# Small vectors turned into columns by TensorE, and bias and weight loads cut into shorter lines

### What is the reference?

```python
x = x + attention(ln(x))        # softmax(q k^T * scale + bias) v @ proj_w + proj_b, 8 heads of 48
t = tokens(x)
h = gelu(quant(ln(t) @ sign(W1 - mean).T + b1))      # 384 -> 1536
t = t + quant(h @ sign(W2 - mean).T + b2)            # 1536 -> 384
# quant(a) = clip(a * 128 / (max|a| of the group + 1e-5), -128 + 1e-5, 128 - 1e-5)
# zero for images beyond the groups (the flag "live")
```

### Which lines change?

The vectors b1, proj_b, b2 and the q and k part of qkv_b (8 rows of two padded halves) are loaded as 26 rows of 128 floats into part of the bias buffer 1, with the flag as one more element. TensorE transposes them into a ring buffer in a new first step, "turn", ahead of the means; VectorE copies them to SBUF and makes the q and k bias from them. Bias pair 1 is loaded once that is done. Pairs 1 to 3 are loaded with each line cut into 4 segments of 952 floats, and W2 as 4 transfers of 384 columns.

```diff
+VECTORS = (FK, KC, KC, 16)
+ROWS = sum(VECTORS[:3]) + 8
+SEGS = (1, 4, 4, 4)
...
-FIRST = [("mean", 0, 0), ("mean", 0, 1), ("var", 0, 0), ("var", 0, 1), ("rstd", 0, 0), ("rstd", 0, 1)]
+FIRST = [("turn",), ("mean", 0, 0), ("mean", 0, 1), ("var", 0, 0), ("var", 0, 1), ("rstd", 0, 0), ("rstd", 0, 1)]
...
         for r in parts:
-            src = bass.AP(tab.tensor, tab.offset + 2 * p * PTS + r * PITCH, [[1, WD], [PTS, 2], [1, ROW]])
-            eng.dma_start(bias[r * WD:(r + 1) * WD, p % 2, :, :], src).then_inc(bias_in[p], 16)
+            for c in range(SEGS[p]):
+                n = ROW // SEGS[p]
+                src = bass.AP(tab.tensor, tab.offset + 2 * p * PTS + r * PITCH + c * n, [[1, WD], [PTS, 2], [1, n]])
+                eng.dma_start(bias[r * WD:(r + 1) * WD, p % 2, :, c * n:(c + 1) * n], src).then_inc(bias_in[p], 16)
...
-                sp.dma_start(raw[i], (W1, W2)[i].rearrange("(k p) n -> p k n", p=P)).then_inc(raw_in[i], 16)
+                src = (W1, W2)[i].rearrange("(k p) n -> p k n", p=P)
+                for c in range(cols[i] // C):
+                    at = slice(c * C, (c + 1) * C)
+                    sp.dma_start(raw[i][:, :, at], src[:, :, at]).then_inc(raw_in[i], 16)
...
-            for hh in range(2):
-                at = qkv_b[hh * D:hh * D + 1]
-                sp.dma_start(qkb_in[SEAT * hh:SEAT * hh + D, :],
-                             bass.AP(at.tensor, at.offset, [[1, D], [2 * D, 2 * PAIRS]])).then_inc(S["qkb_in_s"], 16)
+            at = 0
+            for n, vector in zip(VECTORS, (b1, proj_b, b2)):
+                sp.dma_start(vectors[at:at + n, :], vector.rearrange("(k p) -> k p", p=P)).then_inc(S["vec_in"], 16)
+                at += n
+            sp.dma_start(vectors[at:at + 2 * PAIRS, :].rearrange("c (h d) -> c h d", d=SEAT)[:, :, 0:D],
+                         qkv_b[0:2 * C].rearrange("(c h d) -> c h d", h=2, d=D)).then_inc(S["vec_in"], 16)
+            sp.dma_start(live_row, live_in).then_inc(S["vec_in"], 16)
...
             load_bias(sp, 0, range(RT // 2))
+
+            read(sp, ("turn",))
             load_bias(sp, 1, range(RT))
-        with nc.allow_non_contiguous_dma(reason="biases by partition"):
-            sp.dma_start(pb[:, :], proj_b.rearrange("(k p) -> p k", p=P)).then_inc(S["late_in"], 16)
-            sp.dma_start(b1s[:, :], b1.rearrange("(k p) -> p k", p=P)).then_inc(S["late_in"], 16)
-            sp.dma_start(b2s[:, :], b2.rearrange("(k p) -> p k", p=P)).then_inc(S["late_in"], 16)
-            sp.dma_start(flag[:, :], live_in.to_broadcast([P, 1])).then_inc(S["flag_in"], 16)
...
+        def turn_vectors():
+
+            buf, done = taken(pe, ("turn",))
+            pe.wait_ge(S["vec_in"], 80)
+            pe.wait_ge(S["masks"], 2)
+            nc.tensor.transpose(buf[:, 0:ROWS], vectors, ident[0:ROWS, 0:ROWS])
+            nc.tensor.matmul(buf[:, ROWS:ROWS + 1], live_row.to_broadcast([1, P]), ident[0:1, 0:1], start=True, stop=True)\
+                .then_inc(done, 1)
...
         lift(slice(0, 2 * C), KC)
-        dve.wait_ge(S["qkb_in_s"], 32)
+        buf, done = filled(dve, ("turn",))
+        nc.vector.tensor_copy(cols_in[:, :], buf[:, 0:ROWS + 1]).then_inc(S["cols_ready"], 1)
         dve.wait_ge(S["masks"], 7)
-        nc.vector.tensor_scalar(qkb_in[:, :], qkb_in[:, :], WS, None, ALU.mult).then_inc(S["qkb_ready"], 1)
+        nc.vector.scalar_tensor_tensor(out=qkb[:, :], in0=buf[:, ROWS - 2 * PAIRS:ROWS], scalar=WS, in1=qkb_cs[:, :],
+                                       op0=ALU.mult, op1=ALU.add).then_inc(done, 1)
         for f in range(2):
             inverse(0, f)
-        dve.wait_ge(S["qkb_ready"], 1)
-        nc.vector.tensor_tensor(qkb[:, :], qkb_in[:, :], qkb_cs[:, :], ALU.add).then_inc(S["qkb_ready"], 1)
```

More of the change, by code:

```diff
@@ L150, in bank_of @@
     return at if n < len(PIECES) - 1 else slice(at.start - HALF, at.stop - HALF)
-WITH_TILE = ("qkh", "v", "m", "ct", "s", "rb", "gsum", "lot", "pa", "pb", "mean", "var", "rstd", "ot", "fa", "fb", "gam")
+WITH_TILE = ("turn", "qkh", "v", "m", "ct", "s", "rb", "gsum", "lot", "pa", "pb", "mean", "var", "rstd", "ot", "fa", "fb", "gam")
 def ring_places():
@@ L213, in program @@
     rc, sums = (sbuf(n, [P, 2, HT2]) for n in ("rc", "sums"))
[L214 to L217, removed]
+    qkb, qkb_cs = (sbuf(n, [P, 2 * PAIRS]) for n in ("qkb", "qkb_cs"))
+    cols_in = sbuf("cols_in", [P, ROWS + 1])
+    b1s, pb, b2s = (cols_in[:, at:at + n] for at, n in ((0, FK), (FK, KC), (FK + KC, KC)))
+    flag = cols_in[:, ROWS:ROWS + 1]
+    hi, lo = (sbuf(n, [P, 1]) for n in ("hi", "lo"))
     am = sbuf("am", [P, 2, 2 * FK + 1])
@@ L262, in program @@
     w2p = small[0:MH, 8:8 + 2 * 32].rearrange("p (a n) -> p a n", a=2)
+    small = small[:, 8 + 2 * 32:]
+    vectors = small[0:ROWS, 0:P]
+    live_row = small[0:1, P:P + 1]
     wp = qk_flat[:, 2 * N:2 * N + PAIRS * C].rearrange("p (k n) -> p k n", n=C)
@@ L288, in program @@
     free = [sem(f"free{i}") for i in range(len(tiles))]
-    names = ("iotas", "pads", "consts", "masks", "mlp_in", "mlp2_in", "wqkv_in", "qkb_in_s", "late_in", "flag_in",
-             "coord", "hid_ready", "tab_ready", "tab_made", "tab_out", "lifted", "wh_ready", "wl_ready", "qkb_ready",
+    names = ("iotas", "pads", "consts", "masks", "mlp_in", "mlp2_in", "wqkv_in", "vec_in",
+             "coord", "hid_ready", "tab_ready", "tab_made", "tab_out", "lifted", "wh_ready", "wl_ready", "cols_ready",
              "pool_added", "xc_ready", "sq_ready", "xs_ready", "sqs_ready", "rstd_ready", "folded", "xn_ready",
@@ L489, in _ @@
         nc.gpsimd.memset(eps[:, 1:2], 1e-5).then_inc(S["consts"], 1)
-        nc.gpsimd.memset(qkb_in[:, :], 0.0).then_inc(S["qkb_pads"], 1)
+        nc.gpsimd.memset(vectors, 0.0).then_inc(S["qkb_pads"], 1)
         n = 0
@@ L535, in fold_rows @@
             nonlocal folds
-            pool.wait_ge(raw_in[i], 16)
+            pool.wait_ge(raw_in[i], 16 * cols[i] // C)
             at = slice(block * BLOCK, (block + 1) * BLOCK)
@@ L566, in add_bias @@
             read(pool, ("s", u, j))
-            pool.wait_ge(bias_in[u // 2], 16 * RT)
+            pool.wait_ge(bias_in[u // 2], 16 * RT * SEGS[u // 2])
             scores = lines(probs(u, j))
@@ L809, in _ @@
             table_chunk(c)
+        turn_vectors()
         for f in range(2):
@@ L858, in qk_high @@
             if (s, p) == (0, 0):
-                act.wait_ge(S["qkb_ready"], 2)
+                read(act, ("turn",))
             nc.scalar.activation(qk[:, p, KH if s else QH, :], buf[:, :] if s else backwards(buf[:, :]),
@@ L904, in lift_image @@
         def lift_image():
-            act.wait_ge(S["late_in"], 48)
             for m in range(KC):
@@ L940, in first_out @@
                 act.wait_ge(S["pool_added"], sum(at <= (5 + 2 * f, NT - 1) for at in POOLED))
-            if o == f == 0:
-                act.wait_ge(S["late_in"], 48)
             parts = 2 if (o, f) == (FK - 1, 1) else 1
@@ L1068, in row_max @@
             if f == 0 and n == 0:
-                dve.wait_ge(bias_in[p], 16 * RT)
+                dve.wait_ge(bias_in[p], 16 * RT * SEGS[p])
             buf, done = filled(dve, ("m", u, n))
@@ L1244, in _ @@
         scale_of(0, 2 * FK + 1)
-        dve.wait_ge(S["flag_in"], 16)
-        nc.vector.tensor_scalar(hi[:, :], flag[:, :], CLIP, None, ALU.mult).then_inc(S["bound"], 1)
-        nc.vector.tensor_scalar(lo[:, :], flag[:, :], -CLIP, None, ALU.mult).then_inc(S["bound"], 1)
+        dve.wait_ge(S["cols_ready"], 1)
+        nc.vector.tensor_scalar(hi[:, :], flag, CLIP, None, ALU.mult).then_inc(S["bound"], 1)
+        nc.vector.tensor_scalar(lo[:, :], flag, -CLIP, None, ALU.mult).then_inc(S["bound"], 1)
         for f in range(2):
```

### What did one profiled run look like?

How to read it: one execution, slowest core, us unless ns; L and a number is a source line. 1 busy time by engine, 2 the same in 40 slices (tenths; PEclk the granted TensorE clock), 3 DMA queues, 4 the chain that set the end, 5 groups by cost and what they waited for, 6 DMA issues and landing times.

```text
span 358.6 us, 4560 instructions; the slowest of 8 cores (355.6 to 358.6 us)
## 1 busy us (share of the span) xinstructions
PE 313.8 (88%) x1720; PEld 126.0 (35%) x1720; DVE 274.4 (77%) x405; ACT 195.4 (54%) x254; POOL 105.1 (29%) x96
## 2 busy tenths in 40 slices
PE   0559968999999998999899999789999999999960
PEld 0117323442332331232232333134355554544450
DVE  6987777769668676887899889744818776599956
ACT  3646330164454374566688777886562565597030
POOL 6805520022022022088902888164002010000001
PEclk9995998999999999899999999999989999999995
DMA  5919999100000793804973700000000000000004
GB/s 152 242 17 226 238 211 195 7 0 1 2 0 1 163 206 70 260 6 94 206 138 92 240 3 0 1 2 2 0 0 2 0 2 0 1 3 0 0 2 175
DMA packets 11942, 26.51 MB, mean 74 GB/s; under 512 B 6864, under 2 KB 8912, under 8 KB 10896
## 3 DMA queue, kind: packets, MB, share of 16 engines
q1 hardware_dynamic: 9472, 23.96, 28.3%
q10 hardware_dynamic: 2448, 2.26, 2.8%
HBM read 24.47 MB, written 1.70 MB: 73 GB/s over the span
## 4 chain that ended last, share of the span: by engine, by line
PE 61%; DMA 14%; DVE 11%; ACT 7%; issue 4%; SPq 2%; ACTq 1%; DVEq 0%
DMA bias<-tab 12%; PE acc L701 10%; PE ring L796 9%; PE ring L768 9%; PE ring L685 7%; PE ring L635 6%; PE ring L748 5%; PE ring L667 4%; PE ring L655 4%; PE acc L592 2%; DMA bias<-L_conv_mlp_b 2%; DVE ring L1072 2%; ACT xn L923 2%; ACT zp L885 2%; DVE zp L1079 2%
## 5 line engine op out<-in xcount | busy, mean ns | idle before, releaser
L1072 DVE CUSTOM_DVE_ANT_1 ring<-ring,bias 128x1024 f32<-128x1024 f32 x64 | 77.6, 1238 | 11.5 <-PE ring L667 8.6
L885 ACT ACTIVATE zp<-zp 128x1024 f32<-128x1024 f32 x64 | 66.0, 1048 | 24.2 <-DVE zp L1079 11.2
L701 PE MATMUL acc<-zp,v 128*64 128x512 f32 x256 | 69.3, 623 | 2.2 <-ACT zp L885 2.2
L569 POOL TENSOR_TENSOR zp<-zp,bias 128x1024 f32<-128x1024 f32 x16 | 37.8, 2365 | 108.0 <-ACT zp L878 108.0
L1079 DVE TENSOR_TENSOR zp<-ring,bias 128x1024 f32<-128x1024 f32 x48 | 57.7, 1218 | 10.8 <-PE ring L685 9.7
L685 PE MATMUL ring<-qk 64*128 64x512 f16 x384 | 53.1, 382 | 0.5 <-DVE zp L1079 0.2
L667 PE MATMUL ring<-qk 64*128 64x512 f16 x128 | 35.2, 380 | 7.1 <-DVE cm L1072 2.5
L635 PE MATMUL ring<-xn,room 128*128 128x512 f16 x144 | 34.2, 386 | 0.7 <-DVE xn L373 0.7
L768 PE MATMUL ring<-xn,room 128*128 128x512 f16 x144 | 31.7, 379 | 0.0
L685 PEld LDWEIGHTS ring<-qk 64*128 64x128 f16 x384 | 16.7, 94 | 38.0 <-issue 13.4
L878 ACT ACTIVATE zp<-ring 128x1024 f32<-128x1024 f32 x16 | 16.4, 1022 | 18.7 <-PE ring L685 17.0
(11 more groups left out here) (149 smaller groups left out, 423.0 us busy)
## 6 DMA issues: line engine op xcount, KB each, us to landing
bias<-tab SPq DMA_DIRECT2D x14, 952.0 KB, 18.4
room<-L_ffn_W SPq DMA_DIRECT2D x2, 2304.0 KB, 11.0
bias<-tab ACTq DMA_DIRECT2D x2, 952.0 KB, 16.1
room<-L_conv_qkv_w SPq DMA_DIRECT2D x1, 1728.0 KB, 12.5
t<-x SPq DMA_DIRECT2D x3, 512.0 KB, 6.7
out<-t SPq DMA_DIRECT2D x5, 256.0 KB, 2.2
qk<-L_conv_proj_w SPq DMA_DIRECT2D x2, 288.0 KB, 4.8
qk<-ct ACTq DMA_DIRECT2D x16, 1.0 KB
```

The costliest lines, as they stand in the source:

```text
L569: nc.gpsimd.tensor_tensor(scores, scores, score_bias(u, j), ALU.add).then_inc(S["pool_added"], 1)
L701: last = nc.tensor.matmul(acc[SEAT * hh:SEAT * (hh + 1), f, :], v[:, j, 2 * p + hh, :], zp[:, (u * NT + j) % Z, hh, :], start=first, stop= ...
L885: nc.scalar.activation(probs(u, j), probs(u, j), ACT.Exp, scale=SCALE).then_inc(S["p_ready"], 1)
L1072: nc.vector.tensor_tensor_reduce(out=image(buf[:, :]), in0=image(buf[:, :]), in1=max_bias(u, hh, i), scale=1.0, scalar=-3.0e38, op0=ALU.ad ...
```

### What were the times without the change?

| what | us |
|---|---|
| median of 3 runs | 360.66 (359.57 to 361.42) |
| profiled execution, time | 360.44 |
| profiled execution, span of its slowest core (2) | 358.6 |
| TensorE matmul busy | 313.8 (88%) |
| VectorE busy | 274.4 (77%) |
| ScalarE busy | 195.4 (54%) |
| GpSimd busy | 105.1 (29%) |
| data from tab on the chain of waits | 12% of the span |

### What did the forecast say?

The prediction took the kernel as bound by a chain of waits, through the layer norm at the start and later bias pairs 2 and 3: 360.7 + 4.1 - 2.0 = 362.8 us, range 359.3 to 365.2.

### Faster or slower?

New time over old: 1.0099, so slower.

The changed kernel took 365.12 us (median of 4, 363.46 to 366.16) against 360.72 us for the kernel before in the same rounds (359.57 to 361.42). The ratio, which compares runs side by side and so is not the quotient of the two medians, is 1.0099 with a 95% interval of 1.0062 to 1.0136: slower by about 3.6 us. Medians are of all executions; ratios leave out a few of up to 405 us, in which the cores of one die showed a lower clock, with the kernel before too.

What follows compares the result with a forecast made beforehand.

Steps and rivals of the forecast that it cites:

- The start's term: From the tables through layer norm to first projection: variance matmuls wait behind VectorE's lift, turn delays means; +4.1 us.
- the gain on the bias: Loads of bias pairs 2 and 3: shorter lines win back at most 2.6 us of VectorE waiting; 2.0 us taken.
- the lack of slack: Between the rstd matmuls and the first scores: nothing has slack, so the delay of about 3.8 us stays.
- 3.8 us for the held variances: Layer norm: variance matmuls begin near 31.1 instead of 26.65, so rstd matmuls begin near 34.9 instead of 31.02.
- The 0.3 us for the turn: At the start: the turn itself puts about 0.3 us ahead of the means.
- W1 moving at 260 GB/s in 1.5 KB lines: Weight load W1, cited for the bias pairs: it moves at 260 GB/s in such lines, so no loss was expected.
- W2 in four pieces: Load of W2: no engine shows a wait on it, so its pieces give about 0.
- the removal of the four-byte column loads: SyncE's issue, held 33.87 us by these columns: they end long before anything wants them; removing them gives nothing.

### Why was the prediction right, and where it was not?

The forecast was 362.8 us, 359.3 to 365.2, slower; the kernel before took 360.72 us and the changed one 365.12 us, near the upper end. The kernel became slower by the cause that was named: TensorE's variance matmuls of the layer norm wait for a ring buffer that VectorE frees late. The start's term held in mechanism; the other term of the sum, the gain on the bias, was wrong. That the measured time lies inside the range is luck in part, since errors cancelled: the start and the lack of slack made the sum too high, the bias gain that did not come and the lower clock that it left out made it too low.

The main cause is shown from both sides. The new first step, in which TensorE turns the small vectors into columns, takes a buffer of a ring of three. So the first variance step, the fourth user, waits until VectorE has read the turned vectors, and VectorE does that only behind its 1.76 us step on the weights (the lift). With the turn moved behind the variance steps and all else kept, the kernel took 360.79 us, ratio 0.9994 (0.9981 to 1.0008) where the change had 1.0099 (1.0062 to 1.0136). With only such a wait added to the kernel before, it took 363.61 us, ratio 1.0084 (1.0057 to 1.0111). The changed kernel with all lines whole, so with the new step and vectors alone, took 362.66 us, ratio 1.0060 (1.0034 to 1.0085). Its interval overlaps that of the whole change; whether the shorter lines add the rest is not shown.

- Start, forecast +4.1 us: right in mechanism, 3.8 us for the held variances somewhat too large. On the slowest core the matmuls that spread the reciprocal roots (rstd) begin 3.09 us later (34.11 against 31.02), forecast at 34.9. Half of the 0.8 us lies ahead of the variance matmuls, which began at 30.68 and not 31.1. The other half is the gap behind them: I had put the roots and reciprocals in line behind all 16; the first half's root ran at 32.58, while the second half's matmuls were still going, so the rstd matmuls followed without a gap. The 0.3 us for the turn was 0.2 us at the means (20.48 against 20.27) and nothing at the lift, which began no later than before (28.70 against 28.97).
- "Nothing between there and the first scores has slack", a step that missed. Over the eight cores the median delay of 3.75 us at the rstd matmuls is 2.84 us at the first q output. Before, TensorE stood still for 0.73 us ahead of most of the first projection (37.89 us on core 2), waiting for the low parts of the normalised input, which VectorE and GpSimd make; after, its projection matmuls run on from 37.70 us without a gap, and most of the 0.9 us vanished there. On core 0 the same gap shrank from 1.15 to 0.24 us, which is all of it. Before, GpSimd came to its share of these parts (35.60 us) straight from a 4.84 us step on the weights, which the variances do not hold back; after, it had stood idle 2.27 us ahead of it.
- What the sum had no term for: the clock. Not the first low stretch: behind an idle time of 8.22 us TensorE was granted 0.50 of its 2.4 GHz, which is 1.2 GHz, from 27 to 39 us, but behind the 4.39 us of before it was granted 0.50 as well, from 27 to 36 us, so this stretch only ended about as much later as the work in it. But on the slowest core the low stretches on the v projections between 54 and 70 us grew (clock 0.62 in 54 to 62 us and 0.79 in 62 to 70, before 0.81 and 1.00): two groups of 18 matmuls that took 4.79 and 3.11 us took 5.64 and 4.51 us. By the first score plus bias that core was 4.0 us late, of which 1.8 us came after the first q output (2.2 us there). The section "What's actually happening" of the page "TensorE: Matmul & The Clock Gate" in the Trainium skill says that the array's clock is gated by how busy the array has been, half rate being 1.2 GHz; the trace agrees, with 0.50 granted behind both idle times. That the longer low stretch in 54 to 62 us follows from the first wait is not shown. A clock that low in these 8 us appeared only in kernels with the wait: on the slowest core here (0.62), on core 5 of the one with the new step and vectors alone (0.58), and on cores 2 and 3 of the kernel before with its variances held (0.62, 0.57). On no core of the kernel before, of the one with the turn moved or of the one with only the shorter lines was 54 to 62 us below 0.80.
- Bias pairs, forecast -2.0 us: wrong. VectorE waited 3.2 us for pairs 2 and 3 of the bias on the slowest core, before 2.6 us; over the eight cores it was 0.6 to 3.2 us, before 0.3 to 2.6. The step that failed was to take the better part of the wait as won by shorter lines. From first issue to landing pair 2 took 22.4 us with lines of 3.8 KB and 22.5 us with lines of 15.2 KB, pair 3 22.5 and 21.8 us, so line length was not what set the time; what did stays open. The forecast had leaned on W1 moving at 260 GB/s in 1.5 KB lines; that was no evidence that shorter bias lines gain. The table "Specifications" of the page "DMA: Bandwidth & Descriptors" in the Trainium skill asks for 512 bytes or more in a transfer for line rate; both kinds of bias line lie far above, and the trace agrees, in that neither ran faster. The kernel before with only the shorter lines took 361.75 us, ratio 1.0032 (0.9998 to 1.0067).
- W2 in four pieces and the removal of the four-byte column loads, forecast about 0: no run had either alone. With the turn moved, both were in the kernel and it ran at the time of before, so together with the lines they changed it by no more than its interval allows, 0.9981 to 1.0008.

Summed: 3.1 us at the rstd matmuls, less 0.9 us of slack (2.2 us at the first q output), plus 1.8 us up to the first score plus bias, where the two groups of v projections took 2.3 us longer at the lower clock, is 4.0 us on the slowest core; at the end of that profile 3.0 us remained (span 361.6 against 358.6 us), and over the runs the ratio gives 3.6 us. In between, this core of the kernel before had another low stretch, clock 0.79 in 142 to 150 us, and none there after the change: at the first issue of pair 3 the delay was 2.3 us (168.14 against 165.81), and the load of pair 3, 0.7 us longer, made it 3.0. The eight cores fit: at the first store of the output the median core was 3.2 us later (353.63 against 350.43) and the slowest 3.1 us (356.33 against 353.25).

### What carries over to other kernels?

A new user of a ring of buffers costs what its last reader is late: look at which step takes the same buffer next and where the reader stands in its own engine's order. The turning of the vectors took TensorE 0.4 us here, and the buffer it held delayed the next steps by 3 us; moving it behind the four steps of means and variances made it free, since its result was wanted only then. And a load wins time by other line lengths only if the line length sets its rate: compare issue to landing, not the wait that one hopes to remove.

### What did the runs show of the hardware that was not expected?

- With the variance steps held, in each of three kernels, the cores lay further apart at the first score plus bias: 4.0 us after the change, 3.4 us with the new step and vectors alone and 2.3 us with the variances held in the kernel before, against 1.4 us before, one execution each. That this spread adds to the time is not shown: at the first store of the output the changed kernel's slowest core was 3.1 us later than before and its median core 3.2 us; in the kernel before with its variances held it was 4.7 and 3.5 us.
- Cutting each bias transfer in four raised the issues of a pair from 4 to 16, for pair 3 to 8.53 us of SyncE's issuing in place of 1.95 us, and the load landed 22.5 us behind its first issue in place of 21.8 us (pair 2: 22.4 in place of 22.5): nearly all of the longer issuing hides behind the transfer.
